# Expert registers loaded a block ahead, row scatters spread out, and layer 1's first sums at a later block

**Trace summary.** How to read it: one execution, slowest core, us unless ns; L and a number is a source line. 1 busy time by engine, 2 the same in 40 slices (tenths; PEclk the granted TensorE clock), 3 DMA queues, 4 the chain that set the end, 5 groups by cost and what they waited for, 6 DMA issues and landing times.

```text
span 1223.8 us, 17400 instructions
## 1 busy us (share of the span) xinstructions
PE 1023.3 (84%) x4400; PEld 676.6 (55%) x4400; DVE 472.1 (39%) x1379; ACT 331.4 (27%) x921; POOL 335.4 (27%) x346
## 2 busy tenths in 40 slices
PE   5999777776888888888888888888988983899993
PEld 4775445444555555555555555565555642688661
DVE  5564764111222222222333433333566342553233
ACT  2312111222223233232323323432112430134320
POOL 3066777500000000002233232005678005310004
PEclk9899887889999999999999999989999897799996
DMA  9999322766444444445665665635447302213324
GB/s 352 376 362 372 144 95 104 263 226 190 129 138 140 137 141 137 143 135 173 181 180 182 179 182 176 214 124 192 125 142 232 107 13 77 79 37 94 109 71 146
DMA packets 120034, 201.85 MB, mean 165 GB/s; under 512 B 16527, under 2 KB 81039, under 8 KB 119047
## 3 DMA queue, kind: packets, MB, share of 16 engines
q1 hardware_dynamic: 104583, 158.78, 39.9%
q0 software_dynamic: 15360, 41.96, 10.8%
HBM read 115.75 MB, written 84.93 MB: 164 GB/s over the span
## 4 chain that ended last, share of the span: by engine, by line
PE 72%; issue 9%; DMA 6%; DVE 6%; POOL 4%; ACT 1%; SPq 1%; POOLq 0%; DVEq 0%; ACTq 0%
PE banks L827 26%; PE banks L851 17%; PE banks L837 4%; DMA xb<-xg 4%; PE banks L794 4%; POOL yk L579 3%; PE banks L731 2%; DMA yk<-yg,slot_idx 2%; PE banks L665 2%; PE banks L673 2%; PE banks L690 2%; PE banks L784 1%; POOL xg L588 1%; PE banks L739 1%; PE banks L920 1%
## 5 line engine op out<-in xcount | busy, mean ns | idle before, releaser
L827 PE MATMUL banks<-wgu,xt 128*128 x944 | 386.7, 492 | 85.4 <-issue 85.2
L579 POOL DMA_INDIRECT yk<-yg,slot_idx x160 | 153.2, 957 | 631.5 <-issue 331.9
L1495 DVE COPY ht<-banks 88x256 f32<-88x256 f32 x268 | 112.6, 420 | 398.2 <-PE banks L837 394.8
L851 PE MATMUL banks<-wd,ht 88*128 88x256 f32 x944 | 249.2, 387 | 4.7 <-DVE ht L1495 4.4
L827 PEld LDWEIGHTS banks<-wgu,xt 128*128 128x128 f32 x944 | 146.7, 195 | 171.4 <-issue 170.3
L1131 ACT ACTIVATE sg<-banks 128x176 f32<-128x176 f32 x268 | 85.0, 317 | 475.5 <-PE banks L827 475.2
L851 PEld LDWEIGHTS banks<-wd,ht 88*128 88x128 f32 x944 | 164.3, 194 | 25.4 <-DVE ht L1495 8.2
L565 POOL DMA_INDIRECT xg<-tok,slot_idx x128 | 131.2, 1025 | 87.3 <-issue 32.3
L1501 DVE TENSOR_TENSOR hid<-sg,banks 128x176 f32<-128x176 f32 x268 | 90.5, 338 | 140.1 <-ACT sg L1131 139.5
L1137 ACT COPY yb<-banks 128x256 f32<-128x256 f32 x236 | 87.7, 372 | 141.0 <-PE banks L851 141.0
L794 PEld LDWEIGHTS banks<-cst,xb 128*128 128x128 f32 x472 | 67.1, 144 | 82.4 <-issue 37.7
(11 more groups left out here) (228 smaller groups left out, 842.8 us busy)
## 6 DMA issues: line engine op xcount, KB each, us to landing
wd<-in_wdn SPq DMA_DIRECT2D x236, 176.0 KB
xb<-xg SPq DMA_DIRECT2D x236, 128.0 KB, 2.7
yg<-yb SPq DMA_DIRECT2D x236, 128.0 KB, 1.7
xg<-zeros SPq DMA_DIRECT2D x46, 640.0 KB, 4.5
wgu<-in_wgu SPq DMA_DIRECT2D x1, 4576.0 KB, 19.1
wgu<-in_wgu SPq DMA_DIRECT2D x2, 2112.0 KB, 11.4
wgu<-in_wgu SPq DMA_DIRECT2D x2, 1408.0 KB, 7.3
xg<-tok,slot_idx POOLq DMA_INDIRECT x160, 2.8
```

Source lines behind the costliest of these rows:

```text
L579: pool.indirect_dma_start(yk[:, n % YK_RING, :], None, y, bass.IndirectOffsetOnAxis(ap=idx[:, t, k:k + 1], axis=0))\
L827: mm = pe.matmul(bank[2 + k.g % 2][:, 0:2 * F0], rows_, weights, start=c == 0, stop=c == 1, skip_group_check=True)
L851: mm = pe.matmul(bank[7][:, 0:D], ht[:, k.g % 2, c, :], weights, start=start and c == 0, stop=c == 1 and (k.routed or k.part == 1), skip_g ...
L1495: v.tensor_copy(ht[:, k.g % 2].rearrange("p c n -> p (c n)"), bank[6][0:FH, 0:D]).then_inc(ht_done, 1)
```

**Timings so far.**

| | us |
|---|---|
| median of 3 runs (lowest, highest) | 1226.02 (1222.83, 1229.02) |
| the profiled execution | 1225.91 |
| its span | 1223.8 |
| TensorE busy | 1023.3 (84%) |
| VectorE, ScalarE, POOL busy | 472.1, 331.4, 335.4 |

**Reference program.**

```python
xn = _layernorm(x)
x = x + _L0_attn_ref(xn, ...) + _L0_ffn_ref(xn, ...)   # linear attention; 32 experts, top 8, and a shared expert
xn = _layernorm(x)
x = x + _L1_attn_ref(xn, ...) + _L1_ffn_ref(xn, ...)   # gated linear recurrence; 8 experts, top 2, and a shared expert
```

**Modification.** Three edits:

- **The register is loaded earlier.** A new function `block_expert(k)` holds the load. It is called for block g+2 in iteration g, behind the second half of block g+1's product and ahead of block g+2's transposes, and for blocks 0 and 1 ahead of the loop. Two registers alternate (`expert[k.g % 2]`).
- **Scatters of layer 0 wait for TensorE's progress.** Scatter i of the first half waits for `sh_dn_mm` of 5 + i//3 (i below 32) and then for `kv_mm` of 1 + (i-32)//2; scatter i of the second half waits for `gu_mm` of 1 + i, so it goes out in block i or later.
- **Layer 1's first sums move** from iterations 233 to 248 (one each) to `PREP_AT[1] + TABLE_AT + 8` = 242 to 252 (three in two).

```diff
--- before.py
+++ after.py
@@ -114,14 +114,14 @@
 
 
 GATHERS = 2 * SCATTERS + 2 * SCATTERS1
+PREP_AT = (NB + 8 + SCATTERS, LAYER0_BLOCKS + 3 + (SCATTERS - 1) * 2 // 5 + 1)
 COMBINE_AT = {}
 for _n in range(SCATTERS):
     COMBINE_AT.setdefault(NB + 8 + _n, []).append(_n)
     COMBINE_AT.setdefault(LAYER0_BLOCKS + 3 + _n * 2 // 5, []).append(SCATTERS + _n)
 for _n in range(SCATTERS1):
-    COMBINE_AT.setdefault(LAYER0_BLOCKS + SHARED1 + NB1 + 4 + _n, []).append(2 * SCATTERS + _n)
+    COMBINE_AT.setdefault(PREP_AT[1] + TABLE_AT + 8 + _n * 2 // 3, []).append(2 * SCATTERS + _n)
     COMBINE_AT.setdefault(ALL_BLOCKS + _n // 2, []).append(2 * SCATTERS + SCATTERS1 + _n)
-PREP_AT = (NB + 8 + SCATTERS, LAYER0_BLOCKS + 3 + (SCATTERS - 1) * 2 // 5 + 1)
 RECUR_AT = PREP_AT[1] + LOGITS_AT + 2
 END_AT = max(RECUR_AT + LAST_STEP, max(COMBINE_AT) + 1)
 
@@ -552,18 +552,25 @@
                 v.tensor_tensor(x, x, row[:, R_BO:R_BO + D].unsqueeze(1).to_broadcast([P, 4, D]), ALU.add)\
                     .then_inc(bo_added, 1)
 
-            for h in range(2):
+            def rows_out(h):
+
                 pool.wait_ge(slots_done, h + 1)
                 for s in range(FILL_DEPTH):
                     pool.wait_ge(fill_in[s], 16 * of_ring(FILLS * (h + 1), s, FILL_DEPTH))
-                for t in range(HT * h, HT * h + HT):
-                    for k in range(TOPK0):
-                        n = TOPK0 * t + k
-                        s = n % SCATTER_DEPTH
-                        if n >= SCATTER_DEPTH:
-                            pool.wait_ge(scat_in[s], 16 * (n // SCATTER_DEPTH))
-                        pool.indirect_dma_start(xg[h], bass.IndirectOffsetOnAxis(ap=slot_idx[:, t, k:k + 1], axis=0),
-                                                tok[:, t, :], None).then_inc(scat_in[s], 16)
+                for i in range(SCATTERS):
+                    t, k = HT * h + i // TOPK0, i % TOPK0
+                    n = TOPK0 * t + k
+                    s = n % SCATTER_DEPTH
+                    if n >= SCATTER_DEPTH:
+                        pool.wait_ge(scat_in[s], 16 * (n // SCATTER_DEPTH))
+                    if h == 1:
+                        pool.wait_ge(gu_mm, 1 + i)
+                    elif i < SCATTERS // 2:
+                        pool.wait_ge(sh_dn_mm, 5 + i // 3)
+                    else:
+                        pool.wait_ge(kv_mm, 1 + (i - SCATTERS // 2) // 2)
+                    pool.indirect_dma_start(xg[h], bass.IndirectOffsetOnAxis(ap=slot_idx[:, t, k:k + 1], axis=0),
+                                            tok[:, t, :], None).then_inc(scat_in[s], 16)
 
             def outputs_in(layer, h):
                 per, y = (TOPK0, TOPK1)[layer], (yg, yg1)[layer][h]
@@ -588,6 +595,8 @@
                         pool.indirect_dma_start(xg1[h], bass.IndirectOffsetOnAxis(ap=slot_idx1[:, t, k:k + 1], axis=0),
                                                 tok[:, t, :], None).then_inc(scat1_in[h], 16)
 
+            rows_out(0)
+            rows_out(1)
             outputs_in(0, 0)
             rows_out1(0)
             outputs_in(0, 1)
@@ -794,7 +803,16 @@
                     mm = pe.transpose(bank[4][:, c * P:(c + 1) * P], xb[:, k.n % XB_RING, c * P:(c + 1) * P], eye)
                 mm.then_inc(x_tp, 1)
 
-            expert = [None]
+            expert = [None, None]
+
+            def block_expert(k):
+
+                if k.layer == 0:
+                    expert[k.g % 2] = pe.value_load(table[0:1, k.half, k.b:k.b + 1], min_val=0, max_val=E0 - 1)
+                elif k.routed:
+                    if k.b == 0:
+                        pe.wait_ge(table1_done, k.half + 1)
+                    expert[k.g % 2] = pe.value_load(table1[0:1, k.half, k.b:k.b + 1], min_val=0, max_val=E1 - 1)
 
             def block_up(k, c):
                 if c == 0:
@@ -804,20 +822,16 @@
                         pe.wait_ge(xt_done, k.n + 1)
                 if k.layer == 0:
                     if c == 0:
-                        expert[0] = pe.value_load(table[0:1, k.half, k.b:k.b + 1], min_val=0, max_val=E0 - 1)
                         for part, (first, _) in enumerate(W_CHUNKS):
                             if k.g == first:
                                 pe.wait_ge(w_in[part], 16)
                     rows_ = xt[:, k.n % 2, c, :]
-                    weights = wgu[:, bass.ds(expert[0], 1), c, :].rearrange("p a n -> p (a n)")
+                    weights = wgu[:, bass.ds(expert[k.g % 2], 1), c, :].rearrange("p a n -> p (a n)")
                 elif k.routed:
-                    if c == 0:
-                        if k.b == 0:
-                            pe.wait_ge(table1_done, k.half + 1)
-                            pe.wait_ge(wgu1_in, 32)
-                        expert[0] = pe.value_load(table1[0:1, k.half, k.b:k.b + 1], min_val=0, max_val=E1 - 1)
+                    if c == 0 and k.b == 0:
+                        pe.wait_ge(wgu1_in, 32)
                     rows_ = xt[:, k.n % 2, c, :]
-                    weights = wgu_1[:, bass.ds(expert[0], 1), c, :].rearrange("p a n -> p (a n)")
+                    weights = wgu_1[:, bass.ds(expert[k.g % 2], 1), c, :].rearrange("p a n -> p (a n)")
                 else:
                     if c == 0 and k.b == 0:
                         pe.wait_ge(shared1_in, 32)
@@ -1012,6 +1026,8 @@
 
             block_turn(BLOCKS[0])
             block_turn(BLOCKS[1])
+            block_expert(BLOCKS[0])
+            block_expert(BLOCKS[1])
             block_up(BLOCKS[0], 0)
             block_up(BLOCKS[0], 1)
             for g in range(END_AT):
@@ -1022,6 +1038,8 @@
                     block_hidden_turn(BLOCKS[g])
                 if nxt:
                     block_up(nxt, 1)
+                if g + 2 < ALL_BLOCKS:
+                    block_expert(BLOCKS[g + 2])
                 if g + 2 < ALL_BLOCKS and BLOCKS[g + 2].routed:
                     block_turn(BLOCKS[g + 2])
                 steps(g, 0)
```

**Effect.** The changed kernel takes **1096.15 us** (median of 10 runs, 1085.45 to 1103.39), the kernel before 1223.09 us in 10 runs beside it (1211.82 to 1229.02): a ratio of 0.896, 95% interval 0.892 to 0.899. The profiled execution of the changed kernel took 1089.63 us with a span of 1087.5, 6.5 us under its median; another execution of it was profiled later (`after_again`, span 1099.1), and where a stage differs between the two, both are given.

A forecast was written before the change was run, and what follows sets the result against it. TensorE was taken to bound the block loop, idling at an exposed register load; -94 -5.5 +0.7 -10.5 -3 -1.5 -21 -3 = -137.8 us from 1225.91 gave 1088 us, range 1070 to 1135.

The forecast's parts named there:

- before block 0: Ahead of the loop, a second register load ahead of block 0 costs +0.7 us.
- 170 to 190: 20 blocks beside layer 1's routing: 13 or so plain ones gain 0.62 us each, in all -10.5 us.
- 239 to the end: After 1061 us, chunks and output matmuls already cover most register loads, so only -1.5 us.
- The register load: Layer 0's blocks: moved off the wait for xt, the load overlaps; block 3.205 to 2.57 us, -94 us over 148 blocks.
- the point where they balance: From xt copy to next product: at 0.29 us or less the TensorE array, not the xt chain, is the bound.
- The slack in the new place: Around the moved load, four queued or due products and transposes hide it, as it no longer waits for xt.
- Blocks 0 to 22: Under weight pieces the transfer sets the time; 9 or 10 of 22 blocks gain 0.6 us each: -5.5 us.
- The scatters: Layer 0's scatters, spread over phase A and beside blocks 0 to 63, cost 0.
- Rival 3: Blocks before 64: spread scatters hold up the xb loads, up to 189 us more, 1277 us; chance 0.02.
- The first sums: Layer 1 from iteration 233: VectorE's 21.11 us wait goes, -21 us, and -3 more from TensorE's slow clock.
- The stage of the gathers: From 856.4 to 944 us POOL's gathers set the pace, so TensorE's savings are waited away: 0.
- Rivals 1 and 2: Layer 0's blocks: another chain paces them, about 1141 us, chance 0.13; the load isn't hidden, about 1182 us, chance 0.07.

The follow-up runs named there:

- reg_only: The kernel before with the register edit alone: 1118.79 us, ratio 0.917.
- load_first: The kernel before with layer 0's register load in the same gap but ahead of the waits for hid and xt: 1127.98 us, ratio 0.924.
- loads_2: The changed kernel with layer 0's register load issued twice in its new place: 1134.67 us, ratio 0.929.
- no_spread: The changed kernel without its scatter edit, layer 0's scatters in one burst: 1099.53 us, ratio 0.900; timed again 1097.57 us, ratio 0.896.
- split_all: The changed kernel with the weight pieces issued beside the blocks cut to one expert each, layer 1's shared weights later: 1073.70 us, ratio 0.879.
- split_early: The changed kernel with weight pieces of one expert each and a block's rows issued an iteration earlier: 1064.88 us, ratio 0.872.
- scatters_only: The kernel before with layer 0's scatters spread and nothing else: 1222.27 us in 12 runs against 1220.67, ratio 1.001.

**Why the prediction was right, and where a step was off.**

The forecast of 1088 us stands 8 us below the median of 1096 and inside the range; the saving is 127 us by the medians, 138 by my sum. So the sum was 11 us too large, and 3 of them don't show in the time by luck: I subtracted from 1226, and the median of the ten runs before is 1223. My terms against the two profiled executions (forecast | first profile | after_again, us):

| stage | forecast | first | again |
|---|---|---|---|
| before block 0 | +0.7 | +1.5 | +0.5 |
| blocks 0 to 22 | -5.5 | -8.1 | -5.5 |
| 22 to 170 | -94 | -92.9 | -87.7 |
| 170 to 190 | -10.5 | -7.5 | -5.2 |
| 190 to 220 | 0 | +0.7 | -1.2 |
| 220 to 229 | -3 | -5.3 | -2.0 |
| 229 to 239 | -24 | -23.3 | -22.0 |
| 239 to the end | -1.5 | -1.5 | -1.6 |
| sum | -137.8 | -136.3 | -124.7 |

**The register load: right.** It is hidden in its new place, the block is 2.54 us (forecast 2.57, ends 2.48 and 2.70), and reg_only shows the gain by itself. The array was not quite the bound: the chain through `xt` was, with 0.30 us from copy to product against the 0.29 that I had put as the point where they balance. I had taken the first product at 0.59 like the second; it takes 0.64 (401.19 to 401.83). The reason that I gave, that the load stood behind a wait that ends late, is shown by load_first. That the long stretch came out at -92.9 for -94 is partly luck: 148 blocks of 2.54 would have been -98, and longer single blocks, that of block 168 below among them, took 5 us of it back in the first profile and 11 in the second.

**The slack in the new place: overrated where I said why it is hidden.** "Four products and transposes are queued or due around it" is true, but they cover one load and 0.39 us more. loads_2 shows that a second load costs 38 us.

**The step that was off** is the stretch from 100 to 190: it was costed at 0.635 and 0.62 a block with the waits for `xb` behind pieces of weights confined to 215 to 310.5 us. Layer 1's weights come in two pieces of 1408 KB at iterations 163 and 169, and the rows issued next are those of blocks 168 and 174. In the trace before, the step to block 168, from the product before to its own, took 3.22 us, and TensorE waited for no rows at either place. At 2.54 us a block the rows behind a piece are late: the step to block 168 took 3.9 us in the first profile and 7.2 in after_again (7.9, 7.8 and 8.2 in the three profiles of no_spread and reg_only). The waits at blocks 168 and 174 in after_again are

```profile
PE banks L803 <- DMA xb<-xg: 7.7, 2, 4.2
```

and in the first profile 1.2 and 3.8 us. In split_all and in split_early, which cut these pieces too, the step to block 168 takes 2.54 us, and blocks 100 to 190 take 245.0 and 238.5 us, so the cause is shown. My terms made these 90 blocks 240.9 us; they took 246.6 in the first profile, the luckier of the two, and 253.7 in after_again: 6 and 13 us too long, where the whole forecast lies 8 below the median.

**Blocks 0 to 22: right in kind, larger in the first profile.** The transfer sets the time under each piece, as said; the execution profiled first lost less to it than the second (-8.1 and -5.5).

**The scatters: right.** Nothing, shown by scatters_only and by after_again beside no_spread_again. Rival 3, the slower one, is refuted: 134.4 us for the 42 blocks with a scatter each and no piece, and 107.4 in the changed kernel against 106.6 in no_spread.

**The first sums: right, a little overrated.** -23.3 in the stage for a forecast of -24; alone they bring 19 us of median. The stage was long in the profile of the kernel before (75.7 us, 72.7 to 74.1 in the other kernels with the old sums), so 19 is the better figure. No wait appeared at the new place, and the doubled sums cost nothing.

**The stage of the gathers: right.** 90.6 before, 91.4 and 89.4 after, whatever TensorE saved ahead of it.

Rivals 1 and 2 fall with the period of 2.54 us.

**What to carry to other kernels.**

In this loop a register load cost nothing where matmuls were queued ahead of it, and its full 0.65 us where it stood behind a wait that ends late: put it ahead of the wait, then count how many more the place would hold. After a loop gets faster, go through every transfer that was hidden by its old pace, those far from the edit too: a load two iterations ahead had 6.4 us of cover and now has 5.1. Large transfers on a queue that also feeds the loop belong in pieces of the order of what the loop loads (here 352 KB beside loads of 128 and 176), and a buffer that is free should be filled before the queue meets a wait.

**What the runs showed of the hardware beyond that.**

A wait costs more than its length. The granted clock about the wait for block 9's rows:

```profile
236.40:245.40 9.00, 9.00 (x43) 5.91 (x41) 2.70 (x7) 3.26 (x10) 3.51 (x4) 1.00 0.90 323
245.40:251.00 5.60, 0.11 (x2) 0.03 (x1) 0.34 (x1) 0.32 (x1) 0.95 (x1) 0.81 0.97 341
251.00:256.00 5.00, 5.00 (x14) 3.50 (x15) 0.42 (x1) 0.74 (x2) 0.00 (x0) 0.53 0.36 119
256.00:262.00 6.00, 6.00 (x31) 4.21 (x29) 1.86 (x5) 2.52 (x8) 2.09 (x3) 1.00 0.61 184
```

It fell during the 5.6 us in which TensorE did nothing, and the next 5 us ran near the lower of its two levels (0.53, 1.2 GHz): a down product took 1.91 us instead of 1.03, the halves of gate and up 1.38 and 1.22 instead of 0.81 and 0.76 (the rows behind the piece above), and two pairs of transposes 0.69 and 0.63 instead of 0.38. That is 2.5 us on top of such a wait: by the starts, blocks 8 and 9 take 13.0 us together for 5.1, and 5.5 of the difference is the wait. It fits that split_early, with 19 us of waits fewer in blocks 0 to 22 than the first profile and 21 fewer than after_again, took 24 and 27 us less there.

The waits behind large pieces differ between executions of one program: the step to block 168 took 3.9 and 7.2 us in two profiles of the changed kernel, which differ by 11.6 us in their spans, 4.7 of it in blocks 100 to 170. A single profile can flatter a change by that much.
